# Routed stages with one tile per expert in a fixed order, overflow tiles in the middle, early first weights, and a second round in reverse order

### What is the reference?

```python
# stage C: 8 experts, H = 1024, D = 512
topk_vals, topk_idx = jax.lax.top_k(softmax(x @ gate_W + gate_b), 2)
boost = x
for i in range(2):
    eo = (relu(boost @ W1[e] + b1[e]) @ W2[e] + b2[e])    # e = topk_idx[:, :, i] of the token
    outs.append(eo)
    if i < 1:
        boost = boost + 0.5 * eo
fused = sum(topk_vals[:, :, i:i+1] * outs[i] for i in range(2))
return layer_norm(x + fused)

# stage F: 8 experts, H = D = 512
scores, expert_idx = jax.lax.top_k(softmax(x @ router_w.T), 2)
h = x @ up_proj[e]
out_e = (silu(h[..., :512]) * h[..., 512:]) @ down_proj[e]
out = sum of out_e over the token's two experts, weighted by scores / sum(scores)
```

### Which lines change?

A round now has tile j for expert j (j = 0 to 7) and overflow tiles (3 in C, 7 in F) for experts with more than 128 tokens. The order of tiles is 0 to 3, overflow, 4 to 7 in the first round and in F, and 7 to 4, overflow, 3 to 0 in the second round. The number of tiles is as before. The experts of the fixed tiles are constants, so the first two tiles' weights are loaded as soon as the slots come free, ahead of the norm and the routing. The second round's first two tiles (experts 7 and 6) use the weights that the first round left in the two slots and are not loaded. The down weights of the last tile but one of each round in C are split into a second buffer, in the memory of c_back. The places' computation is done in another order: places first, the overflow tiles' experts behind.

```diff
+        c_w2_last = hi_lo(flat(c_back), 8)
...
+        def around(first, extra, last):
+            return [*first, *range(EXPERTS, EXPERTS + extra), *last]
+
+        ROUNDS = [around(range(4), TILES_C - EXPERTS, range(4, 8)),
+                  around(range(7, 3, -1), TILES_C - EXPERTS, range(3, -1, -1)),
+                  around(range(4), TILES_F - EXPERTS, range(4, 8))]
+        GROUPS_OF = [((0, 1), (1, 4), (EXPERTS, TILES_C), (4, 8)), ((7, 8), (4, 7), (EXPERTS, TILES_C), (0, 4)),
+                     ((0, 1), (1, 4), (EXPERTS, TILES_F), (4, 8))]
+        SECOND, THIRD = TILES_C, 2 * TILES_C
+        KEPT = (SECOND, SECOND + 1)
...
+        def w2_of(q):
+            return c_w2_last if q in (SECOND - 2, THIRD - 2) else c_w2
...
@@ ScalarE, tiles()
-                act.wait_ge(rows_sent, 16 * NT * (min(q0 // TILES_C, 2) + (1 if q0 < 2 * TILES_C else 2)))
...
                 if first:
                     first(q0)
+                act.wait_ge(rows_sent, 16 * NT * (round_of(q0) + (1 if q0 < THIRD else 2)))
+                load_tiles(0)
+                load_tiles(1)
                 rows_turned()
+                load_tiles(2)
+                load_tiles(3)
                 hidden(q0)
                 rows_turned()
...
@@ ScalarE, stage C (VectorE's w2_lower in the same order)
                 def after(q):
-                    if q + 1 < 2 * TILES_C:
+                    if q + 2 not in (SECOND, SECOND + 1, THIRD, THIRD + 1):
                         w2_upper(q + 1)
+                    if q + 3 in (SECOND, THIRD):
+                        w2_upper(q + 2)
...
@@ SyncE
+            def routed_load(q, weights, a, b, landed):
+
+                j, k = block_of(q), slot_of(q)
+                if j < EXPERTS:
+                    e = j
+                else:
+                    row_of = round_of(q) % 2
+                    e = sp.value_load(c_te[0:1, row_of, j - EXPERTS:j - EXPERTS + 1].bitcast(I32), min_val=0,
+                                      max_val=EXPERTS - 1)
+                sp.dma_start(wbuf[:, k, a:b], weights[bass.ds(e, 1), :, a:b].rearrange("o p n -> (o p) n")) \
+                    .then_inc(landed[k], 16)
...
@@ SyncE, stage C
-                sp.wait_ge(ln_rows, NT * NORMS.index("C") + 1)
-                sp.dma_start(c_b2[0:EXPERTS], t["b2"]).then_inc(stage_w_in, 16)
-                sp.dma_start(c_const, t["sel"]).then_inc(stage_w_in, 16)
-                sp.wait_ge(tiles_known, 1)
...
                 for q in range(2):
                     sp.wait_ge(slot_free, 3 + q)
                     up(q)
                     down(q)
+                sp.wait_ge(ln_rows, NT * NORMS.index("C") + 1)
+                sp.dma_start(c_b2[0:EXPERTS], t["b2"]).then_inc(stage_w_in, 16)
+                sp.dma_start(c_const, t["sel"]).then_inc(stage_w_in, 16)
                 up(2)
                 sp.wait_ge(tiles_known, 2)
-                for q in range(2 * TILES_C):
-                    if q + 2 < 2 * TILES_C:
+                for q in range(THIRD):
+                    if q + 2 < THIRD and q + 2 not in KEPT:
                         down(q + 2)
-                    if q + 3 < 2 * TILES_C:
+                    if q + 3 < THIRD and q + 3 not in KEPT:
                         up(q + 3)
...
@@ SyncE, stage F
+                for q in (THIRD, THIRD + 1):
+                    sp.wait_ge(slot_free, 6 + q - THIRD)
+                    up(q)
+                    down(q)
                 sp.wait_ge(ln_rows, NT * NORMS.index("F") + 1)
                 sp.dma_start(c_const, t["sel"]).then_inc(stage_w_in, 16)
+                up(THIRD + 2)
                 sp.wait_ge(tiles_known, (2 if "C" in stages else 0) + 1)
```

More of the change, by code:

```diff
@@ L249, in perceiver_kernel @@
         c_w2 = hi_lo(ar.take(8 * D), 8)
+        c_w2_last = hi_lo(flat(c_back), 8)
         c_sum, c_w, c_nmx = stat(4), stat(8), stat(4)
-        c_tl, c_tend, c_tst = stat(8), stat(8), stat(8)
+        c_tl, c_tend, c_tst, c_first = stat(8), stat(8), stat(8), stat(8)
         c_slot = stat(8).rearrange("p (k t) -> p k t", k=2)
@@ L255, in perceiver_kernel, with round_of, block_of, slot_of @@
         moe_out = nc.dram_tensor("moe_out", (TILES_F * P, D), F32, kind="Internal").ap()
[L257 to L265, removed]
+        def around(first, extra, last):
[7 more added lines that the diff above has]
+        KEPT = (SECOND, SECOND + 1)
+        def round_of(q):
+            return min(q // TILES_C, 2)
+        def block_of(q):
+            return ROUNDS[round_of(q)][q - TILES_C * round_of(q)]
+        def slot_of(q):
+            return (q + round_of(q) - (1 if q >= THIRD else 0)) % 2
+        def loads_before(q):
+            return 16 * sum(slot_of(m) == slot_of(q) and m not in KEPT for m in range(q + 1))
+        def splits_before(q):
+            return 2 * (q + 1 if q < SECOND else q)
+        def w2_of(q):
+            return c_w2_last if q in (SECOND - 2, THIRD - 2) else c_w2
         fill_at = {}
-        TILE_GROUPS = (0, 1, 4)
         ar = Carve()
@@ L369, in perceiver_kernel @@
         rows_back = [sem("rows%d_back" % n) for n in range(2 * NT)]
-        tiles_in = [sem("first_tile_in"), sem("next_tiles_in"), sem("last_tiles_in")]
+        tiles_in = [sem("tiles%d_in" % n) for n in range(4)]
         tile_out = [sem("even_tile_out"), sem("odd_tile_out")]
@@ L672, in rows_turned @@
                 def rows_turned(q):
-                    j = place_of(q)
-                    if j in TILE_GROUPS:
-                        pe.wait_ge(tiles_in[TILE_GROUPS.index(j)], 16 * (min(q // TILES_C, 2) + 1))
+                    j, r = block_of(q), round_of(q)
+                    for (a, b), landed in zip(GROUPS_OF[r], tiles_in):
+                        if a <= j < b:
+                            pe.wait_ge(landed, 16 * (r + 1))
                     bank = ringS.claim(pe)
@@ L682, in products @@
                 def products(q):
-                    k, count = weights_at(q)
-                    pe.wait_ge(up_in[k], count)
+                    k = slot_of(q)
+                    pe.wait_ge(up_in[k], loads_before(q))
                     pe.wait_ge(ringS.emptied, fill_at["rows", q])
@@ L733, in down @@
                 def down(q):
-                    pe.wait_ge(w2_split, 2 * (q + 1))
+                    pe.wait_ge(w2_split, splits_before(q))
                     pe.wait_ge(hid_split, 2 * (q + 1))
-                    hid = c_hid16[q % 2]
+                    hid, w2 = c_hid16[q % 2], w2_of(q)
                     group(ringS, lambda b: ps[:, b, :],
-                          [(hid[m][:, f, :], c_w2[n][:, f, :]) for f in range(8) for m, n in ((0, 0), (0, 1), (1, 0))])
+                          [(hid[m][:, f, :], w2[n][:, f, :]) for f in range(8) for m, n in ((0, 0), (0, 1), (1, 0))])
                 pe.wait_ge(oh_made, 1)
@@ L757, in down @@
                 def down(q):
-                    k, count = weights_at(q)
-                    j = place_of(q)
-                    pe.wait_ge(down_in[k], count)
+                    k, j = slot_of(q), q - THIRD
+                    pe.wait_ge(down_in[k], loads_before(q))
                     pe.wait_ge(hid_made, j + 1)
@@ L1179, in rows_out, with load_tiles @@
                     act.wait_ge(ringS.emptied, takes.off + takes.n)
-                    j = place_of(q)
+                    j = block_of(q)
                     act.dma_start(moe_out[P * j:P * (j + 1), :], c_rows[:, q % 2, :]).then_inc(tile_out[q % 2], 16)
-                act.wait_ge(rows_sent, 16 * NT * (min(q0 // TILES_C, 2) + (1 if q0 < 2 * TILES_C else 2)))
-                cuts = TILE_GROUPS + (n_tiles,)
-                for g in range(3):
-                    a, b = cuts[g:g + 2]
+                def load_tiles(g):
+                    a, b = GROUPS_OF[round_of(q0)][g]
                     act.dma_start(c_xt[:, a:b, :], moe_in[P * a:P * b, :].rearrange("(j p) d -> p j d", p=P)) \
@@ L1207, in w2_upper @@
                 def w2_upper(q):
-                    k, count = weights_at(q)
-                    act.wait_ge(down_in[k], count)
+                    k = slot_of(q)
+                    act.wait_ge(down_in[k], loads_before(q))
                     for m in range(2):
-                        nc.scalar.activation(flat(c_w2[0])[:, 2048 * m:2048 * (m + 1)],
+                        nc.scalar.activation(flat(w2_of(q)[0])[:, 2048 * m:2048 * (m + 1)],
                                              wbuf[:, k, 4096 + 2048 * m:4096 + 2048 * (m + 1)], ACT.Copy,
@@ L1236, in after @@
                 def after(q):
-                    if q + 1 < 2 * TILES_C:
+                    if q + 2 not in (SECOND, SECOND + 1, THIRD, THIRD + 1):
                         w2_upper(q + 1)
-                act.wait_ge(tiles_known, 1)
+                    if q + 3 in (SECOND, THIRD):
+                        w2_upper(q + 2)
                 for r in range(2):
@@ L1350, in hidden @@
                 def hidden(q):
-                    if place_of(q):
```

(109 more changed lines are left out.)

### Where does the old version spend its time?

How to read it: one execution, slowest core, us unless ns; L and a number is a source line. 1 busy time by engine, 2 the same in 40 slices (tenths; PEclk the granted TensorE clock), 3 DMA queues, 4 the chain that set the end, 5 groups by cost and what they waited for, 6 DMA issues and landing times.

```text
span 2433.5 us, 28850 instructions
## 1 busy us (share of the span) xinstructions
PE 2065.9 (85%) x11448; PEld 1190.5 (49%) x11448; DVE 1190.9 (49%) x2318; ACT 876.6 (36%) x1489; POOL 636.1 (26%) x268
## 2 busy tenths in 40 slices
PE   7989889898989887689599699589998967773996
PEld 3555455555555463244277377344444323232884
DVE  4545454545545467933434334422424769982111
ACT  3445443534444443121146446311122534430221
POOL 3253443626263410000100100000000059971001
PEclk9999999999999998889689899799999669896998
DMA  7020120202021122010468778656940000005785
GB/s 273 1 82 25 58 72 11 82 1 82 1 82 29 31 88 86 26 43 1 164 247 346 294 285 342 247 197 210 349 178 7 0 0 0 1 0 206 286 311 195
DMA packets 77973, 300.37 MB, mean 123 GB/s; under 512 B 6544, under 2 KB 37520, under 8 KB 64320
## 3 DMA queue, kind: packets, MB, share of 16 engines
q1 hardware_dynamic: 65072, 270.75, 30.2%
q10 hardware_dynamic: 10208, 19.40, 2.2%
q0 software_dynamic: 2560, 8.39, 1.0%
HBM read 283.57 MB, written 18.87 MB: 124 GB/s over the span
## 4 chain that ended last, share of the span: by engine, by line
PE 64%; issue 8%; DVE 8%; POOL 8%; ACT 7%; DMA 5%; SPq 1%; POOLq 0%; ACTq 0%; DVEq 0%
PE ps L424 39%; PE ps L693 11%; ACT arena L1049 3%; PE ps L831 2%; POOL arena L1424 2%; POOL arena L1435 2%; PE ps L514 2%; DMA wbuf<-in_ctxT 2%; PE ps L502 2%; PE ps L794 2%; POOL arena L1383 2%; DVE arena L1595 1%; PE ps L530 1%; DVE wbuf L1595 1%; POOL arena L1389 1%
## 5 line engine op out<-in xcount | busy, mean ns | idle before, releaser
L424 PE MATMUL ps<-arena,wbuf 128*128 128x400 f16 (+2 forms) x1920 | 451.7, 389 | 17.2 <-issue 15.0
L424 PE MATMUL ps<-wbuf,arena 128*128 128x512 f16 (+2 forms) x1528 | 403.6, 420 | 5.2 <-DVE arena L1595 4.5
L424 PEld LDWEIGHTS ps<-arena,wbuf 128*128 128x128 f16 (+1 forms) x1920 | 217.6, 117 | 230.8 <-issue 127.1
L693 PEld LDWEIGHTS ps<-arena,wbuf 128*128 128x128 f32 x2368 | 280.3, 198 | 16.6 <-issue 13.9
L693 PE MATMUL ps<-arena,wbuf 128*128 128x128 f32 x2368 | 281.4, 281 | 5.8 <-issue 5.8
L424 PEld LDWEIGHTS ps<-wbuf,arena 128*128 128x128 f16 (+2 forms) x1528 | 171.8, 116 | 213.5 <-issue 71.4
L1383 POOL TENSOR_TENSOR arena<-arena,cols 128x1601 f32<-128x1601 f32 x64 | 181.4, 2856 | 356.7 <-DVE small L1632 356.1
L1595 DVE SCALAR_TENSOR_TENSOR arena<-ps,arena 128x512 f16<-128x512 f32 (+2 forms) x236 | 140.3, 632 | 226.6 <-ACT arena L1002 226.6
L979 ACT ACTIVATE arena<-ps 128x512 f32<-128x512 f32 x150 | 93.8, 635 | 397.2 <-PE ps L424 238.6
L1595 DVE SCALAR_TENSOR_TENSOR wbuf<-ps,wbuf 128x400 f16<-128x400 f32 (+3 forms) x256 | 138.0, 576 | 173.7 <-ACT wbuf L1002 172.9
L1002 ACT ACTIVATE wbuf<-ps 128x400 f16<-128x400 f32 (+3 forms) x256 | 121.5, 510 | 196.2 <-PE ps L424 193.2
(11 more groups left out here) (267 smaller groups left out, 2616.4 us busy)
## 6 DMA issues: line engine op xcount, KB each, us to landing
wbuf<-in_wC SPq DMA_DIRECT2D x22, 2052.0 KB, 7.6
wbuf<-in_wC SPq DMA_DIRECT2D x22, 2048.0 KB, 11.8
wbuf<-in_wF SPq DMA_DIRECT2D x15, 2048.0 KB, 8.5
wbuf<-in_ctx SPq DMA_DIRECT2D x48, 512.0 KB, 7.6
arena<-in_ctxT SPq DMA_DIRECT2D x24, 800.0 KB, 7.6
wbuf<-in_wF SPq DMA_DIRECT2D x15, 1024.0 KB, 7.9
wbuf<-in_wB SPq DMA_DIRECT2D x12, 1024.0 KB, 8.8
wbuf<-in_ctxT SPq DMA_DIRECT2D x14, 800.0 KB, 8.2
```

The source lines that it names most:

```text
L424: mm = nc.tensor.matmul(out(bank), a, b, start=(k == 0), stop=(k == len(pairs) - 1))
L693: mm = nc.tensor.matmul(ps[:, bank, P * f:P * (f + 1)], up[:, c, P * o:P * (o + 1)], c_xg[:, c, :], start=(c == 0), stop=(c == C - 1))
```

### What were the times without the change?

| | |
|---|---|
| time, median of 3 runs | 2433.5 us (2432.45 to 2436.94) |
| the profiled execution's own time | 2435.72 us |
| its span | 2433.5 us |
| TensorE busy (PE) | 2065.9 us, 85% |
| VectorE, ScalarE, GpSimd busy | 1190.9, 876.6, 636.1 us |
| read from HBM | 283.57 MB |

### What was predicted before the run?

The prediction took TensorE to bound the kernel inside the routed rounds, with gains only where it stands still at round starts or ends: 15.5 + 10.5 + 18 = 44 us off, 2389 us, range 2378 to 2403.

### Did it help?

The edit saved 1.7% of the run time.

The changed kernel takes 2394.18 us (median of 4 runs, 2391.19 to 2395.27) against 2433.91 us before: a ratio of 0.9833 with a 95% interval of 0.9816 to 0.985. The profiled execution has a span of 2392.3 us. TensorE is busy 2061.0 us in place of 2065.9; HBM reads are 275.18 MB in place of 283.57. So the work is nearly the same, and what went was standing still.

A forecast was written before the change was run, and what follows sets the result against it.

The forecast's parts named there:

- C's first tile: Start of C's first round: with weights in before the routing, TensorE restarts at about 1201.7 in place of 1217.4, 15.5 us won.
- F's first tile: Start of F: the last send lands in 2.8 us in place of 13.34, 10.5 us won.
- The round ends: Ends of C's two rounds: with the second split buffer the last down product starts earlier and runs quicker, 18 us counted.
- Kept weights: Routed rounds: 8 MB of loads removed, but where TensorE waits for rows, not weights; nothing counted.
- What the prediction feared most: Within rounds: each of 37 tiles waits 1.5 us for its weights, costing 55 us and ending near 2445 us.
- give-back of a few us: At the routing: the sel load queues behind the early weights and could give back a few us; not in the sum.
- the first products: Start of each round: the first products still run at the low clock; no gain counted.

### Why was the prediction right, and where it was off?

**What the gain consists of.** The kernel became 39.7 us faster because weight traffic no longer stands between the routing and the first tiles, and because each round's last weight split no longer waits for a down product. With the first tiles' weight loads alone put back to their old place, the kernel took 2424.4 us in place of 2394.2; with the second split buffer alone taken away, 2410.0; with both undone, 2442.2, which is none of the gain.

**C's first tile.** The prediction took a send's landing (2.77 us) and the first tile's load (2.84 us) from the second round's start, where little else was loading, and got a restart at about 1201.7 us and 15.5 us won; from its own row the sum is 1196.42 + 2.77 + 2.84 = 1202.0, a slip of 0.3. Measured: 1200.88, and a gap of 5.36 us in place of 21.54. With the weights loaded late again, the gap was 21.13. The transfers themselves show why: C's sends needed 12.1 us (median) to land in the kernel before, 2.7 in the changed one, and 12.0 with the weights late; the first tile's load needed 5.6, 2.5 and 5.7. The Trainium skill's page "DMA: Bandwidth & Descriptors", section "Issuing engines are not separate DMA queues", says that transfers started by the scalar, sync and gpsimd engines run on the same 16 DMA engines and interleave. The traces agree: with SyncE's weight loads in flight, GpSimd's sends took 12.1 and 12.0 us in place of 2.7, although GpSimd waits for no load there.

**F's first tile.** Forecast: the last send of F's rows lands in 2.8 us in place of 13.34, 10.5 us won. Measured: 2.71 and 10.6 us; with the weights late again 13.91.

**The round ends.** The last down product of each of C's rounds waited until the one before had released the shared split buffer. Forecast for the second buffer: nearly 10 us at each of two ends, of which 18 were counted. Measured: 10.2 and 10.1 us, 7.3 of them from the earlier split and 2.8 to 2.9 from the product running at the full clock. With the shared buffer back it was 9.6 and 9.9 us. Before the change TensorE had no work for 7.6 us ahead of the first round's last product, and the granted clock, 1.00 in the product ahead, was 0.64 in this one (24 matmuls in 8.27 us); with a gap of 0.3 us it was 1.00 in both (5.37 us).

**Kept weights.** The prediction counted nothing for 8 MB fewer loads, and that held: from the first round's last down product to the second round's first tile it takes 18.0 us before and after, and with only the tile order, the kept weights and the order of the places' arithmetic left of the change nothing was won. What the prediction feared most, that each tile would wait for its weights in the new order, did not come: a tile's period is 12.95 us in C before and after.

**The step that failed.** The prediction allowed for a give-back of a few us and looked for it in the load of sel, a table of constants for the routing, which queues behind the early weights. That load did not matter: it landed at 1181.81 us, and the routing's first transposes came at 1184.94, 3.97 us after the router's matmuls, against 3.98 before. The give-back is a term that the sum did not have. To keep the weights of the first round's last two tiles, the second round starts in the slot where the first one ended, so its last tile lies in the slot that stage D loads first. The loads for both slots then wait for the last tile, and all 8 MB of D's weights start together 7 us ahead of the last tile's write. That write took 7.66 us in place of 4.04 and the fetch behind it 7.66 in place of 3.42; of the 40.7 us won by the last down product, 7.7 were gone when the fetched rows were added. With D's weights held back until the fetches had landed, the two took 2.00 and 3.37 us and the kernel 2387.2 us. So this collision is shown to be the cause of the loss at the end of C.

The result lies within the prediction's range, 5 us above its middle, because the sum erred in both directions: it did not have the 7.7 us of loss, 1.8 at D's first product (15.77 us in place of 13.99, at a granted clock of 0.89 in place of 1.00) and 1.2 at F's router matmuls, nor some 1 us more at C's first tile, 2.3 us more than counted at the round ends and 3.3 us at the first products. That these partly cancel is luck.

**Those 3.3 us cannot be put down to the change.** Behind C's first gap the two products and the bias matmuls between them took 9.52, 9.01 and 3.62 us in place of 10.00, 10.23 and 4.80, at a granted clock of 0.80 in place of 0.70 for the stretch; the clock has two levels, 1.2 and 2.4 GHz, so it rose earlier there. But with the long gap put back they took 8.99, 8.86 and 3.62 us when only the weights were late, and 10.00, 10.23 and 4.80 when the second split buffer was gone as well. The granted clock was 0.85 and 0.71 there, behind gaps of 21.13 and 21.17 us. So the length of the gap alone does not decide it. With the second split buffer alone taken away, and with D's weights held back, the gap was short and the first product as quick as in the changed kernel (9.44 and 9.48 us), so the short gap may help; what decides stays open.

### What carries over to other kernels?

A send or fetch of a few hundred KB that the next stage waits for should be looked at together with all that loads at the same time: moving bulk loads out of its way won 27 us here, and moving others into it lost 7.7 us. When a change moves the release of a buffer, ask what the next stage loads into that buffer, and what will be on the path at that moment. A last step that waits for a shared buffer can be freed by memory that is idle at that point, as the rows' return buffer was.

### What did the runs show of the hardware that was not expected?

The same products behind the same gap ran differently in two kernels whose programs differ only in work that comes more than 100 us later: with gaps of 21.13 and 21.17 us, 64 matmuls took 8.99 and 10.00 us, at granted clocks of 0.85 and 0.71 for the stretch. The router's 32 small matmuls just ahead of the gap in C took 7.00 us in the first (0.50) and 4.32 in the second (0.84), so the kernel that was slower ahead of the gap was quicker behind it.

D's first product took 15.77 us in the changed kernel (0.89), and 13.99 us (1.00) with the first weights loaded late, where the write and the fetch ahead of it ran into the same loads. With D's weights held back, 28 matmuls in D took 10.19 us at 0.72 in place of 7.30 at 1.00, with no idle time longer than 0.82 us just ahead in either kernel. So such a stretch differs by 1 to 3 us from one profile to the next, and a difference of that size in one of them does not show what a change did.
